# Rolling the middle steps of an unrolled attention schedule into a hardware loop

## The chip, the cores and the metric

The kernel runs on one core of one Trainium2 chip. The metric is the device time of one execution in microseconds; the kernel is written in Bass, in which every engine has an instruction stream of its own, and the streams meet only through semaphores. The engines are called PE (TensorE; PEld is its weight load), DVE (VectorE), ACT (ScalarE), POOL (GpSimd) and SP (SyncE, which here only issues transfers). A q behind a name (PEldq, SPq) is the sequencer of the engine: waits, register operations, branches and transfers' issues.

## What is computed

Two transformer layers over 16 sequences of 256 tokens with 128 features, float32. Cut to the parts that matter:

```python
# layer 0: differential attention, causal, 16 heads of width 8 (values 16 wide)
att = softmax(mask(q1 @ k1.T * s)) - lam * softmax(mask(q2 @ k2.T * s))
y   = headnorm(att @ v) * (1 - LAMBDA_INIT)
out = y @ c_w
# layer 1: attention over a window of 128 tokens, 16 heads of width 8
out = softmax(window(q @ k.T) / sqrt(8)) @ v @ wo.T + bo
# each layer also: top-2 of 8 experts (128 -> 512 -> 128, gelu) on the same
# normalised tokens; the kernel gates: x = x + out * silu(experts' mix)
```

## The kernel before

`build` runs four stages for each layer, each a block in which every engine has its own program: `build_layernorm`, `build_router`, `build_experts`, `build_attention`. Between the blocks the engines meet. In the profile attention lies from about 232 to 692 us (layer 0) and from about 942 to 1254 us (layer 1).

`build_experts` (from line 573) goes through 71 tiles of 128 tokens with a schedule that is partly a loop: a first turn of 8 tiles written out, then `eng.Fori(0, 7)` with 8 tiles in its body (line 619), then two turns written out. Its waits go through two helpers: `wait` (line 604), a plain `wait_ge`, and `lone_wait` (line 609), a `wait_ge` followed by an increment of the semaphore `passed` (line 613), that nobody waits for.

`build_attention` (from line 762) treats one sequence (batch b) a step. Every engine's program is `schedule(eng, body)` (line 916), which calls `body(step, r)` in Python for the 21 steps -3 to 17, so all steps are written out. `r` is the step modulo 4 and picks one of `DEEP` = 4 stacks and one of two buffers elsewhere. The steps overlap: in step s the engines project q and k of batch s+3, split them in three bf16 pieces (DVE, L1402 to L1408) and spread them into the stack by 12 transfers (SP, L1052), compute the row maxima of batch s+1 or s+2 (`scores_for_max` on PE, L1112 and L1113, `search` on DVE, L1420), exponentiate the scores of batch s (`scores` on PE, L1112 and L1113 too, `exp` on ACT, L1309), weigh the values (PE, L1203 and L1206, copied by L1314), turn and divide (L1214, L1341, L1469), and finish batch s-1 (head norm on POOL, L946 to L977; the experts' rows are fetched by L987 and mixed by L996 and L999) and batch s-2 (PE turns the rows at L1222 and projects them at L1238, POOL gates and adds at L1008 and L1010).

A step has `UNITS` = 12 units in layer 0, 6 in layer 1. In each unit PE fills two banks for the maxima (`s_bank`, `s_free` says that DVE has read one) and two for the probabilities (`t_bank`, `t_free` says that ACT has read one), in `both_scores` (line 1168): for each of the two banks it first waits for `s_free` of `s_bank[i]` and `t_free` of `t_bank[i]`, then issues the matmuls of both in turn. `ORDER` says in which unit the other uses of PE come; they share the two banks `G`, for which `general` waits on `g_free`. `use(step, name)` counts these uses, so that each wait has its value. `has(step, name)` says whether a step at the edge has a part at all; steps 2 to 12 have all.

The row maxima go back as shift rows: PE turns them (L1229), ACT copies (L1349), DVE splits (L1442), SP writes them into the stack (L1058), and the scores of that batch wait for `shift_in`. Waits in attention go through `wait` (line 910; its semaphore instructions show as L913): `if value > 0: eng.wait_ge(s, value)`. All values are Python integers.

Of the kernel before, what the change touches and what calls it, by code (L numbers as in the profile page):

```python
# [18 lines left out]
QB = SEQ // P  # L19
# [742 lines left out]
def build_attention(nc, R, D, layer):  # L762
# [43 lines left out]
    def has(step, name):  # L806

        if name.startswith("qk"):
            return 0 <= step + 3 <= LAST
        if name == "split":  # L810
            return 0 <= step + SPLIT_AHEAD <= LAST
        if name in ("v", "shift"):
            return 0 <= step + 1 <= LAST
        if name in ("last", f"turn{A - 1}0", f"turn{A - 1}1"):
            return 0 <= step - 1 <= LAST
        if name in ("rows", "out"):
            return 0 <= step - 2 <= LAST
        return 0 <= step <= LAST

    def maxima_of(step, n):  # L820

        batch, m = (step + 1, n + AHEAD) if n + AHEAD < UNITS else (step + 2, n + AHEAD - UNITS)
        if not 0 <= batch <= LAST:
            return None
        return batch, m

    def use(step, name):

        before = sum(has(t, n) for t in range(-3, step) for n in NAMES)
        return before + sum(has(step, n) for n in NAMES[:NAMES.index(name)])  # L830

    with ExitStack() as ctx:
# [34 lines left out]

        v_clear, v_ones = sem("v_clear"), sem("v_ones")
# [38 lines left out]
        def bank_of(step, name):  # L907
            return G[use(step, name) % 2]

        def wait(eng, s, value):  # L910

            if value > 0:
                eng.wait_ge(s, value)  # L913


        def schedule(eng, body):

            for step in range(-3, LAST + 3):
                body(step, step % 4)
# [6 lines left out]
        def _(pool):  # L926
            def copy_tokens(step, b, p):


                if step >= 0:  # L930
                    wait(pool, g_full, use(step - 1, "v") + 1)
                nc.gpsimd.tensor_copy(xb[p][:], R.xnT[:, bass.ds(b * SEQ, SEQ)]).then_inc(xb_ready, 1)  # L932

            def head_variance(b):

                n = [0]

                def link(ins):
                    n[0] += 1
                    ins.then_inc(norm_chain, 1)  # L940
                    wait(pool, norm_chain, b * NORM_LINKS + n[0])
                y0, y1, sqv = (t[:].rearrange("p q h d -> p (q h) d") for t in (*y, sq))
                diff = y1

                wait(pool, divided, b * A + A)
# [12 lines left out]
            def head_norm(b):  # L958

                n = [NORM_LINKS - 3]  # L960

                def link(ins):
                    n[0] += 1
                    ins.then_inc(norm_chain, 1)
                    wait(pool, norm_chain, b * NORM_LINKS + n[0])
# [4 lines left out]
                wait(pool, rstd_ready, b + 1)  # L970
# [5 lines left out]
                wait(pool, refined, b + 1)  # L976
                nc.gpsimd.tensor_tensor(out_rows[:].rearrange("p q (h d) -> p (q h) d", d=VD), diff, wide(rstd[:]), ALU.mult).then_inc(rows_ready, 1)  # L977

            def fetch_ffn(b):


                nc.gpsimd.tensor_copy(slot[:].rearrange("p (t k) -> p t k", k=TOPK), R.slot[:, bass.ds(b * QB, QB), :]).then_inc(slot_ready, 1)
                wait(pool, slot_ready, b + 1)
                for t in range(QB):
                    for k in range(TOPK):
                        i = t * TOPK + k
                        nc.gpsimd.indirect_dma_start(chosen_y[t][k][:], None, D["list_out"],  # L987
                                                     bass.IndirectOffsetOnAxis(slot[:, i:i + 1], 0)).then_inc(gathered, 16)

            def mix_ffn(b):  # L990

                wait(pool, gathered, (b + 1) * (16 * QB * TOPK))
# [4 lines left out]
                wait(pool, mix_chain, b * 6 + 4)  # L997
                for t in range(QB):
                    nc.gpsimd.tensor_tensor(ffn[:, t, :], chosen_y[t][0][:], chosen_y[t][1][:], ALU.add).then_inc(mix_chain, 1)  # L999
                wait(pool, mix_chain, b * 6 + 6)  # L1000
                pool.sem_inc(ffn_ready, 1)

            def gate(step, b):

                tiles = bass.ds(b * QB, QB)
                wait(pool, g_free, use(step, "out") + 1)
                wait(pool, silu_ready, b + 1)
                nc.gpsimd.tensor_tensor(s_rows[:], s_rows[:], silu[:], ALU.mult).then_inc(times_g, 1)  # L1008
                wait(pool, times_g, b + 1)
                nc.gpsimd.tensor_tensor(R.x[:, tiles, :], R.x[:, tiles, :], s_rows[:], ALU.add).then_inc(gated, 1)  # L1010
# [23 lines left out]
        def _(sp):  # L1034
            def fill_pieces(step, b, r, piece):

                pieces = pieces_of[r % 2]
                if piece == 0:
                    wait(sp, t_full, (b - 3) * BANKS)
                    wait(sp, stacked, b * LOADS)  # L1040
                    wait(sp, g_free, use(step, "qk1") + 1)
                elif piece == 1:
                    wait(sp, split_chain, b * 2 + 2)
                else:
                    wait(sp, pieces_ready, b + 1)
# [8 lines left out]
            def fill_shift(b, r):  # L1054
                wait(sp, shift_p_ready, b + 1)
                for c in range(SPLITS):
                    dst = stack[r % DEEP][SHIFT_ROW + c:P:HALF].rearrange("p h (a t) s -> p h a t s", t=2)[:, :, 0:A, 0, :]
                    sp.dma_start(dst, shift_p[:, c, :]).then_inc(shift_in, 16)  # L1058

            def store(b):  # L1060

                wait(sp, gated, b + 1)
# [22 lines left out]
        def _(pe):  # L1085
            def general(step, name):

                wait(pe, g_free, use(step, name) - 1)
# [79 lines left out]
            def both_scores(step, r, n, i):  # L1168
# [3 lines left out]
                if ahead:  # L1172
# [3 lines left out]
                    wait(pe, s_free, b * BANKS + (2 * m + i - 1))  # L1176
                if now:
# [3 lines left out]
                    wait(pe, t_free, step * BANKS + (2 * n + i - 1))  # L1181
# [6 lines left out]
            def weigh(b, p, g, part):  # L1188

                a, group = divmod(g, 2)  # L1190
                if part == 0:
                    pe.wait_ge(t_free, b * BANKS + 6 * (g + 1))

                    wait(pe, y_free, b * GROUPS + (g - 1))
# [37 lines left out]
            def project_out(step):  # L1232

                bank = general(step, "out")
                wait(pe, g_free, use(step, "rows") + 1)
# [41 lines left out]
        def _(act):  # L1277
# [4 lines left out]
            def copy_qk(step, r, b, i):  # L1282
                pieces = pieces_of[(r + 3) % 2]
                if i == 0:
                    wait(act, pieces_ready, b)
                    wait(act, stacked, (b - 1) * LOADS)
# [10 lines left out]
            def copy_v(step, p):  # L1297

                wait(act, weighed, step * (2 * GROUPS))
# [3 lines left out]
            def exp(b, n):  # L1303
                if n % 3 == 0:

                    wait(act, weighed, b * (2 * GROUPS) + 2 * (n // 3 - 1))
# [9 lines left out]
            def log_stat(b):  # L1316
# [3 lines left out]
                wait(act, rstd_log, b + 1)  # L1320
                nc.scalar.activation(rstd[:], rstd[:], ACT.Exp, scale=-0.5).then_inc(rstd_ready, 1)

            def sigmoid_ffn(b):
# [3 lines left out]
                wait(act, silu_chain, b * 2 + 1)  # L1327
                nc.scalar.activation(silu[:], silu[:], ACT.Ln, bias=1.0).then_inc(silu_chain, 1)
                wait(act, silu_chain, b * 2 + 2)
# [6 lines left out]
            def copy_turned(step, b, a, qb):  # L1336

                if qb == 0:
                    wait(act, divided, (b - 1) * A + a + 1)
# [3 lines left out]
            def copy_shift(step, r, b):  # L1343

                wait(act, shift_in, b * SHIFTS)
# [4 lines left out]
                if layer:  # L1350


                    wait(act, divided, b - 2)
# [42 lines left out]
        def _(dve):  # L1396
# [13 lines left out]
            def search(b, n):  # L1410
# [3 lines left out]
                if n == 0:  # L1414
                    wait(dve, shift_ready, b)
# [33 lines left out]
            def divide(step, b, r, a):  # L1449
# [11 lines left out]
                if layer == 0:  # L1461
                    link(nc.vector.reciprocal(rsum, w[:, :, :, VD]))
                    if a == 0:

                        wait(dve, norm_chain, b * NORM_LINKS - (NORM_LINKS - 1))
                    else:
                        wait(dve, rows_ready, b)
# [131 lines left out]
```

## Time and profile before

| | |
|---|---|
| median of 3 runs (lowest to highest) | 1255.49 us (1251.15 to 1258.66) |
| the profiled execution's own time | 1255.49 us |
| its span | 1253.8 us |
| granted TensorE clock, mean | 0.919 |
| busy: PE, DVE, ACT, POOL | 1037.9, 807.3, 794.7, 631.1 us |
| instructions in the trace | 34791 |

The span runs from the first to the last instruction of the profiled execution. Busy times leave out waits, register operations and branches, though the trace has them. "Idle before" is time in which the engine had nothing to run, with the instruction that ended it. A matmul of 256 columns has a modelled length; what PE gets through is better read from starts than from lengths. Clock 1.00 is 2.4 GHz, 0.50 is 1.2 GHz.

### The profile page before, as it was taken

To read this page: it belongs to the slowest core of one execution; us is meant where nothing else is said; L and a number is where in the kernel's file an instruction comes from. 1 tells how busy PE (TensorE), PEld (TensorE's weight loads), DVE (VectorE), ACT (ScalarE), POOL (GpSimd) and SP (SyncE) were. 2 spreads that over 40 slices of the span, in tenths; PEclk is the share of its full clock that TensorE was granted. 3 is DMA by queue.
4 is the path that set the end of the run, shared out by engine and by line. 5 is a ranking of instruction groups with operands and counts; after the bars stand their busy time and mean duration, and the time that the engine had idled before them with its cause. 6 is when DMAs were issued, how large, how long until landed. Compare 5 with 4: busy or idle time off the path is not lost. (4 is left out here: it accounts for less than half of the span.)

```text
span 1253.8 us, 34791 instructions
## 1 busy us (share of the span) xinstructions
PE 1037.9 (83%) x12376; PEld 788.5 (63%) x12376; DVE 807.3 (64%) x1668; ACT 794.7 (63%) x1892; POOL 631.1 (50%) x918
## 2 busy tenths in 40 slices
PE   3439999589999999999899552599995999999995
PEld 3339999446666556656566352599993566666663
DVE  4686566287777777777784148655654676777761
ACT  4755656317888778788888443366551576777773
POOL 6156555010666665666666632655530334555554
PEclk9999999769999999999999855699995799999998
DMA  6502223232223344222330043122222223322210
GB/s 170 147 10 70 67 69 69 73 84 73 62 61 66 77 85 79 62 62 62 69 65 12 9 135 84 30 70 67 70 61 53 70 65 78 78 74 65 74 48 24
DMA packets 144599, 86.22 MB, mean 69 GB/s; under 512 B 16547, under 2 KB 138037, under 8 KB 144469
## 3 DMA queue, kind: packets, MB, share of 16 engines
q1 hardware_dynamic: 135828, 66.72, 21.7%
q0 software_dynamic: 8640, 17.71, 5.8%
q8 instruction: 88, 1.44, 0.5%
q14 instruction: 43, 0.34, 0.1%
HBM read 30.06 MB, written 15.60 MB: 36 GB/s over the span
## 5 line engine op out<-in xcount | busy, mean ns | idle before, releaser
L1420 DVE TENSOR_REDUCE at_maxima<-ps 128x2 f32<-128x512 f32 (+1 forms) x576 | 370.3, 682 | 158.9 <-PE ps L1113 158.1
L1309 ACT ACTIVATE at_probs<-ps 128x512 f32<-128x512 f32 x576 | 316.8, 599 | 53.5 <-PE ps L1113 50.4
L1112 PE MATMUL ps<-tables 64*128 64x256 bf16 (+1 forms) x2304 | 224.9, 257 | 68.8 <-DVE at_maxima L1420 37.7
L1113 PE MATMUL ps<-stack 62*128 62x256 bf16 (+3 forms) x3072 | 254.6, 251 | 0.0
L717 ACT ACTIVATE ex_hid<-ps,ex_w 128x128 f32<-128x128 f32 x568 | 162.5, 369 | 119.9 <-PE ps L690 113.2
L646 POOL DMA_INDIRECT ex_rows<-xn_rows,ex_ids_now x142 | 143.9, 1013 | 111.3 <-PE ps L681 68.8
L1112 PEld LDWEIGHTS ps<-tables 64*128 64x128 bf16 x2304 | 86.7, 95 | 165.9 <-DVE at_maxima L1420 102.6
L750 DVE COPY ex_w<-weights 128x1156 f32 x142 | 109.2, 769 | 104.7 <-issue 103.7
L1113 PEld LDWEIGHTS ps<-stack 62*128 62x128 bf16 (+1 forms) x3072 | 159.4, 98 | 10.5
L987 POOL DMA_INDIRECT at_chosen_y<-list_out,at_slot x128 | 139.5, 1090 | 41.0 <-issue 29.0
L690 PE MATMUL ps<-ex_rowsT,ex_w 128*128 128x128 f32 x1136 | 154.8, 280 | 0.0
L701 PE MATMUL ps<-ex_w,ex_hid 128*128 128x128 f32 x1136 | 150.6, 276 | 1.2 <-DVE ex_result L758 1.2
L690 PEld LDWEIGHTS ps<-ex_rowsT,ex_w 128*128 128x128 f32 x1136 | 141.0, 195 | 1.2
L701 PEld LDWEIGHTS ps<-ex_w,ex_hid 128*128 128x128 f32 x1136 | 138.7, 193 | 1.5 <-issue 1.5
L1203 PE MATMUL ps<-at_probs,at_v 128*32 128x256 f32 x1536 | 124.5, 396 | 3.0 <-ACT at_probs L1309 3.0
L1008 POOL TENSOR_TENSOR at_s_rows<-at_s_rows,at_silu 128x256 f32<-128x256 f32 x32 | 23.3, 727 | 159.6 <-ACT at_s_rows L1361 159.6
L1206 PE MATMUL ps<-at_probs,at_v 128*32 128x128 f32 x1536 | 78.1, 276 | 0.0
L1206 PEld LDWEIGHTS ps<-at_probs,at_v 128*32 128x32 f32 x1536 | 50.5, 111 | 34.1 <-issue 1.8
L1094 PE MATMUL ps<-xnT,wqk 128*128 128x256 f32 x192 | 62.4, 442 | 9.5 <-POOL at_v L1016 9.4
L932 POOL COPY at_xb<-xnT 128x256 f32<-128x256 f32 x32 | 14.0, 437 | 105.0 <-PE ps L1104 53.1
L1314 ACT COPY at_weighed_t<-ps 128x512 f32<-128x512 f32 x96 | 56.7, 591 | 9.5 <-PE ps L1206 6.2
L1214 PE MATMUL ps<-ident,at_weighed_t 128*128 128x128 f32 x384 | 61.4, 282 | 0.1
(188 smaller groups left out, 1505.6 us busy)
## 6 DMA issues: line engine op xcount, KB each, us to landing
stack<-at_pieces SPq DMA_DIRECT2D x192, 128.0 KB, 3.3
stack<-at_pieces SPq DMA_DIRECT2D x192, 64.0 KB
list_out<-ex_result SPq DMA_DIRECT2D x142, 64.0 KB, 1.5
weights<-in_L_w SPq DMA_DIRECT2D x4, 1024.0 KB, 5.7
weights<-in_L_w SPq DMA_DIRECT2D x16, 256.0 KB, 6.5
xn_rows<-xn SPq DMA_DIRECT2D x8, 512.0 KB, 3.7
ex_rows<-xn_rows,ex_ids_now POOLq DMA_INDIRECT x142
x<-in_L_attn_x SPq DMA_DIRECT2D x4, 512.0 KB, 6.2
```

Source lines behind the costliest of these rows:

```text
L646: nc.gpsimd.indirect_dma_start(rows[q][:], None, D["xn_rows"], bass.IndirectOffsetOnAxis(ids[:, q:q + 1], 0)).then_inc(loaded[q], 16)
L690: last = nc.tensor.matmul(hid_ps[q % 2][:, hb * P:(hb + 1) * P], w[q][:, W1 + hb * P:W1 + (hb + 1) * P], rowsT[q % 2][:], start=True, stop ...
L701: last = nc.tensor.matmul(out_ps[q % 2][:, 0:C], hid[q % 2][:, hb, :], w[q][:, W2 + hb * C:W2 + (hb + 1) * C], start=(hb == 0), stop=(hb = ...
L717: last = nc.scalar.activation(hid[q % 2][:, hb, :], hid_ps[q % 2][:, hb * P:(hb + 1) * P], gelu, bias=w[q][:, B1 + hb:B1 + hb + 1])
L750: nc.vector.tensor_copy(w[q][:], weights[:, bass.ds(e, 1), :].rearrange("p o w -> p (o w)"))
L987: nc.gpsimd.indirect_dma_start(chosen_y[t][k][:], None, D["list_out"], bass.IndirectOffsetOnAxis(slot[:, i:i + 1], 0)).then_inc(gathered, 16)
L1112: return nc.tensor.matmul(fine(bank, j), R.eye[tile, j, :], mask[tile], start=(j == 0), stop=True, skip_group_check=(j > 0))
L1113: return nc.tensor.matmul(bank[:, j - 2, :], left(j - 2)[tile], right(j - 2)[tile], start=False, stop=True, skip_group_check=True)
L1203: nc.tensor.matmul(strip, v[p][:, 0, h, :], pr[:, part, at:at + SEQ], start=True, stop=False)
L1206: last = nc.tensor.matmul(strip[:, P:SEQ], v[p][:, 1, h, :], pr[:, 2, at:at + P], start=False, stop=True)
L1309: nc.scalar.activation(probs[:, (n // 3) % 2, n % 3, i * 512:(i + 1) * 512], t_bank[i], ACT.Exp, scale=SCALE).then_inc(t_free, 1)
L1420: nc.vector.tensor_reduce(by_half[:, h0:h0 + heads, a], s_bank[i].rearrange("p (m k) -> p m k", k=P * (late + 1)), AX.X, ALU.max).then_inc ...
```

## The change

In `build_attention` alone, both layers. `schedule` writes out steps -3 to 1, runs steps 2 to 9 as a hardware loop of two turns with four steps in its body, and writes out steps 10 to 17. In the loop `step` is an expression of the loop's register, so that every value that depends on it (waits' values, the batch's place in `xnT`, `x`, `slot`, `gate` and the output) is computed at run time; `has`, `maxima_of`, `use` and `bank_of` learn to deal with such a step. Most waits become `lone_wait`, in the loop and outside of it.

```diff
     def has(step, name):
 
+        if not isinstance(step, int):
+            return True
...
+    FIRST_FULL = 2
+    TURNS = (LAST - 2 - FIRST_FULL) // 4
...
-        if not 0 <= batch <= LAST:
+        if isinstance(batch, int) and not 0 <= batch <= LAST:
             return None
...
     def use(step, name):
 
-        before = sum(has(t, n) for t in range(-3, step) for n in NAMES)
-        return before + sum(has(step, n) for n in NAMES[:NAMES.index(name)])
+        if isinstance(step, int):
+            before = sum(has(t, n) for t in range(-3, step) for n in NAMES)
+            return before + sum(has(step, n) for n in NAMES[:NAMES.index(name)])
+        return step * USES + (use(FIRST_FULL, NAMES[0]) - FIRST_FULL * USES + NAMES.index(name))
...
+        passed = R.passed
...
         def bank_of(step, name):
-            return G[use(step, name) % 2]
+            return G[use(step if isinstance(step, int) else FIRST_FULL, name) % 2]
 
         def wait(eng, s, value):
 
-            if value > 0:
+            if not (isinstance(value, int) and value <= 0):
                 eng.wait_ge(s, value)
 
+        def lone_wait(eng, s, value):
+
+            if not (isinstance(value, int) and value <= 0):
+                eng.wait_ge(s, value)
+                eng.sem_inc(passed, 1)
 
         def schedule(eng, body):
 
-            for step in range(-3, LAST + 3):
+            for step in range(-3, FIRST_FULL):
+                body(step, step % 4)
+            with eng.Fori(0, TURNS) as j:
+                for r in range(4):
+                    body(j * 4 + (FIRST_FULL + r), (FIRST_FULL + r) % 4)
+            for step in range(FIRST_FULL + 4 * TURNS, LAST + 3):
                 body(step, step % 4)
...
@@ both_scores, on PE
-                    wait(pe, s_free, b * BANKS + (2 * m + i - 1))
+                    lone_wait(pe, s_free, b * BANKS + (2 * m + i - 1))
...
-                    wait(pe, t_free, step * BANKS + (2 * n + i - 1))
+                    lone_wait(pe, t_free, step * BANKS + (2 * n + i - 1))
```

Everywhere else too `wait(` becomes `lone_wait(` with the same semaphore and value: on POOL the waits of `copy_tokens`, of the links of `head_variance` and `head_norm` and those on `divided`, `rstd_ready`, `refined`, `slot_ready`, `gathered`, `mix_chain`, `g_free`, `silu_ready` and `times_g`; on SP all waits of `fill_pieces`, `fill_shift` and `store`; on PE `general`, `y_free` in `weigh` and the second wait of `project_out`; on ACT those on `pieces_ready`, `stacked`, `weighed` (in `copy_v` and `exp`), `rstd_log`, `silu_chain`, `divided` and `shift_in`; on DVE those on `shift_ready`, `norm_chain` and `rows_ready`. Waits written as `wait_ge` in the code stay as they are, with values that are registers in the loop.

## Rows read from the trace of the kernel before

**Rows 1.** The page's first part: busy us (share), instructions.
```profile
PE 1037.9 (83%) x12376; PEld 788.5 (63%) x12376; DVE 807.3 (64%) x1668; ACT 794.7 (63%) x1892; POOL 631.1 (50%) x918
```

**Rows 2.** Stretches: length, busy of PE, PEld, DVE, ACT, POOL, clock, DMA.
```profile
388.53:415.76 27.23, 24.99 (x398) 16.35 (x398) 20.91 (x36) 21.88 (x47) 17.78 (x26) 1.00 0.34 69
1029.30:1045.40 16.10, 15.08 (x207) 10.43 (x207) 12.14 (x25) 11.85 (x30) 8.56 (x14) 1.00 0.30 78
```

**Rows 3.** Timeline of PE, one layer-0 step: start, us, operation [idle before].
```profile
406.05 0.38 PE L1112 MATMUL ps<-tables 64*128 64x256 bf16 x4 [0.44 <-ACT at_probs L1309]
...
413.24 0.29 PE L1112 MATMUL ps<-tables 64*128 64x128 bf16 x4 [0.77 <-DVE at_maxima L1420]
...
420.33 0.39 PE L1112 MATMUL ps<-tables 64*128 64x256 bf16 x4
...
425.95 0.29 PE L1112 MATMUL ps<-tables 64*128 64x128 bf16 x4
```

**Rows 4.** Timeline of PE, one layer-1 step.
```profile
1041.31 0.40 PE L1112 MATMUL ps<-tables 64*128 64x256 bf16 x4 [0.35 <-DVE at_maxima L1420]
...
1054.60 0.39 PE L1112 MATMUL ps<-tables 64*128 64x256 bf16 x4 [0.67 <-DVE at_maxima L1420]
```

**Rows 5.** The page's DMA parts: packets, MB, share; issues, landing.
```profile
q8 instruction: 88, 1.44, 0.5%
...
stack<-at_pieces SPq DMA_DIRECT2D x192, 128.0 KB, 3.3
```

**Rows 6.** Attention's wait line, same step: ns, first and last start.
```profile
L913 PEldq EVENT_SEMAPHORE  x34: 51/51/51, 405.9 to 431.1; - x34
```

**Rows 7.** Timeline of 0.5 us, all engines.
```profile
408.99 0.67 DVE L1420 TENSOR_REDUCE at_maxima<-ps 128x4 f32<-128x512 f32 x1
...
409.71 0.11 PEld L1112 LDWEIGHTS ps<-tables 64*128 64x128 bf16 x4 [0.38 <-DVE at_maxima L1420]
```

**Rows 8.** Waits (L913, L613) and register operations (L612), short stretches.
```profile
L913 PEldq EVENT_SEMAPHORE  x1: 51/51/51, 405.9 to 405.9; - x1
...
L913 PEldq EVENT_SEMAPHORE  x2: 51/51/51, 433.7 to 433.8; - x2
...
L613 PEldq EVENT_SEMAPHORE  x2: 51/51/51, 144.0 to 144.1; - x2
...
L612 PEldq ALU_OP  x1: 32/32/32, 144.3 to 144.3; - x1
```

**Rows 9.** Timeline of all engines around L977.
```profile
411.09 1.62 POOL L975 TENSOR_TENSOR at_rstd<-at_rstd,at_stat 128x32 f32<-128x32 f32 x1
...
412.52 1.27 DVE L1420 TENSOR_REDUCE at_maxima<-ps 128x2 f32<-128x512 f32 x2
412.78 1.06 POOL L977 TENSOR_TENSOR at_out_rows<-at_y,at_rstd 128x512 f32<-128x512 f32 x1
...
415.06 0.44 PE L1222 MATMUL ps<-ident,at_out_rows 128*128 128x128 f32 x2
```

**Rows 10.** Who POOL waited for: us in total, times, longest.
```profile
POOL ex_rows L646 <- POOL ex_ids_now L642: 26.9, 29, 1.0
...
POOL at_chosen_y L987 <- POOL at_slot L982: 11.8, 32, 0.5
...
POOL at_slot L982 <- POOL at_ffn L999: 2.5, 15, 0.2
```

**Rows 11.** The loop line of the experts, PE's branch.
```profile
L619 PEldq COMPARE_BRANCH  x14: 76/208/226, 117.5 to 920.2; - x14
```

**Rows 12.** The DMA view's queues, 117 to 209 us, experts' loop.
```profile
q0 software_dynamic: 1543, 3.15, 14.2%
q1 hardware_dynamic: 6912, 3.15, 12.0%
```

**Rows 13.** Stretches, first and last of four (others: 1057.75, 1091.88).
```profile
992.90:996.30 3.40, 3.15 (x32) 1.81 (x32) 1.38 (x2) 1.50 (x3) 2.86 (x8) 0.50 0.38 96
...
1126.02:1129.43 3.41, 3.41 (x34) 1.80 (x34) 2.42 (x4) 1.57 (x3) 0.47 (x1) 0.50 0.57 151
```

More of the change, by code:

```diff
@@ L927, in copy_tokens @@
             def copy_tokens(step, b, p):
-                if step >= 0:
-                    wait(pool, g_full, use(step - 1, "v") + 1)
+                if not isinstance(step, int) or step >= 0:
+                    lone_wait(pool, g_full, use(step - 1, "v") + 1)
                 nc.gpsimd.tensor_copy(xb[p][:], R.xnT[:, bass.ds(b * SEQ, SEQ)]).then_inc(xb_ready, 1)
@@ L990, in mix_ffn @@
             def mix_ffn(b):
-                wait(pool, gathered, (b + 1) * (16 * QB * TOPK))
+                lone_wait(pool, gathered, (b + 1) * (16 * QB * TOPK))
                 for t in range(QB):
@@ L1054, in fill_shift @@
             def fill_shift(b, r):
-                wait(sp, shift_p_ready, b + 1)
+                lone_wait(sp, shift_p_ready, b + 1)
                 for c in range(SPLITS):
@@ L1060, in store @@
             def store(b):
-                wait(sp, gated, b + 1)
+                lone_wait(sp, gated, b + 1)
                 sp.dma_start(D["out"][bass.ds(b * QB, QB)].rearrange("t p c -> p t c"), R.x[:, bass.ds(b * QB, QB), :]).then_inc(stored, 16)
@@ L1086, in general @@
             def general(step, name):
-                wait(pe, g_free, use(step, name) - 1)
+                lone_wait(pe, g_free, use(step, name) - 1)
                 return bank_of(step, name)
@@ L1192, in weigh @@
                     pe.wait_ge(t_free, b * BANKS + 6 * (g + 1))
-                    wait(pe, y_free, b * GROUPS + (g - 1))
+                    lone_wait(pe, y_free, b * GROUPS + (g - 1))
                 pr = probs[:, g % 2]
@@ L1234, in project_out @@
                 bank = general(step, "out")
-                wait(pe, g_free, use(step, "rows") + 1)
+                lone_wait(pe, g_free, use(step, "rows") + 1)
                 for qb in range(QB):
@@ L1284, in copy_qk @@
                 if i == 0:
-                    wait(act, pieces_ready, b)
-                    wait(act, stacked, (b - 1) * LOADS)
+                    lone_wait(act, pieces_ready, b)
+                    lone_wait(act, stacked, (b - 1) * LOADS)
                 bank = bank_of(step, f"qk{i}")
@@ L1297, in copy_v @@
             def copy_v(step, p):
-                wait(act, weighed, step * (2 * GROUPS))
+                lone_wait(act, weighed, step * (2 * GROUPS))
                 act.wait_ge(g_full, use(step, "v") + 1)
@@ L1304, in exp @@
                 if n % 3 == 0:
-                    wait(act, weighed, b * (2 * GROUPS) + 2 * (n // 3 - 1))
+                    lone_wait(act, weighed, b * (2 * GROUPS) + 2 * (n // 3 - 1))
                 for i in range(2):
@@ L1338, in copy_turned @@
                 if qb == 0:
-                    wait(act, divided, (b - 1) * A + a + 1)
+                    lone_wait(act, divided, (b - 1) * A + a + 1)
                 act.wait_ge(g_full, use(step, f"turn{a}{qb}") + 1)
@@ L1343, in copy_shift @@
             def copy_shift(step, r, b):
-                wait(act, shift_in, b * SHIFTS)
+                lone_wait(act, shift_in, b * SHIFTS)
                 act.wait_ge(g_full, use(step, "shift") + 1)
@@ L1350, in copy_shift @@
                 if layer:
-                    wait(act, divided, b - 2)
+                    lone_wait(act, divided, b - 2)
                     by_head = zero_exp[r % DEEP][:].rearrange("p (g h j) -> p h g j", h=2, j=2)
@@ L1414, in search @@
                 if n == 0:
-                    wait(dve, shift_ready, b)
+                    lone_wait(dve, shift_ready, b)
                 for i in range(2):
```

42 lines of the change are left out of this document (21 added, 21 removed).

## The prediction

> **What bounds the kernel now.** I read the page first [rows 1]: PE is busy for 83% of the span, more than any other engine. The edit is inside the two attention stages alone, so the second view is the table of stretches [rows 2]. A middle step of layer 0 takes 27.23 us, with PE busy for 24.99 of them; a middle step of layer 1 takes 16.10, PE busy for 15.08, both at granted clock 1.00. Both stages run at PE's pace plus a few handoffs. Whatever makes PE start later at a handoff costs time; what stays inside another engine's idle time doesn't.
>
> The timeline of one layer-0 step shows where PE stands still [rows 3]: 0.44 us behind ACT, 0.77 behind the row-maximum search L1420 on DVE, and the waits for that search at 420.33 and 425.95, which come just as PE gets there. A layer-1 step has a stop of 0.67 us behind the search, and one of 0.35 ahead of its first block, where it also needs the shift rows from a DMA [rows 4].
>
> **The change, part by part.**
>
> *1. Less code.* Steps 2 to 9 of each layer become two turns of a four-step loop: LAST is 15, so TURNS is 11 // 4 = 2. The program gets shorter by four steps of 21 a layer, and each engine takes one backward branch a layer. I count no gain for the shorter program: the instruction queue took 0.5% of the transfer engines' time [rows 5], and neither step above stops for code.
>
> *2. Waits that stand alone, in all steps.* Before, the first wait of an instruction rides on it; only a second one is an instruction of its own on PE's sequencer, 34 in a layer-0 step [rows 6]. `lone_wait` adds an increment, so every such wait stands alone, and what follows isn't queued until it has passed. In `both_scores` the wait on `s_free` rode on the first matmul; now two standing waits come ahead of it.
> What does that cost at a stop? Riding: DVE's search ends at 408.99 + 0.67 = 409.66 and PE loads weights at 409.71, 0.05 us [rows 7]. Standing: the wait starts at 405.9, the matmul behind it at 406.05 [rows 3, 8], 0.1 to 0.15. Two standing waits start 0.1 apart where nothing holds them, in attention with a whole bank fill between them, and in the experts' loop [rows 8]. So two in a row cost 0.2 to 0.35 in place of 0.05; of the extra 0.15 to 0.3 I take 0.2. Below lies nothing, if PE still had queued work; above 0.3.
> How often in a step? Where DVE works without a pause (two searches from 412.52, no idle time noted before them [rows 9]) a later start of PE fits under DVE's work, and only the last stop of such a run moves what follows. In layer 0 I see three runs: those that end at 413.24, 420.33 and 425.95. That is 3 x 0.2 = 0.6 us a step. In layer 1 the stop of 0.67 counts, and the shift wait overlaps it: 0.25. Over the 8 unrolled steps of each layer: 4.8 + 2.0 = 6.8 us.
>
> *3. Register values, in the 8 rolled steps.* Each wait now compares with a register that is computed just ahead of it. The experts' loop does the same: two waits at 144.0 and 144.1, the register operation at 144.3, 0.03 us long [rows 8]. Between the two waits of a bank fill it adds some 0.1: 0.3 us a stop, 0.9 a step in layer 0. Layer 1: 0.45, as SP computes too before it sends the shift rows. 8 x 0.9 + 8 x 0.45 = 10.8 us. Bounds: no more than part 2's (6.8) if the values are computed ahead of the stop, 0.2 an operation from above, 15.
>
> *4. POOL's chains.* What can be late is `rows_ready`: L977 ends at 412.78 + 1.06 = 413.84, PE reads at 415.06, 1.2 us of slack [rows 9]. A link goes from 0.07 (L977 behind L975, 411.09 + 1.62) to 0.17 (2.5 us over 15 waits of L982, behind a standing wait). The indirect DMA behind its index copy goes from 11.8 / 32 = 0.37 to the experts' 26.9 / 29 = 0.93 [rows 10]. Ten links and one DMA: 10 x 0.1 + 0.56 = 1.6 us, 0.4 more than the slack. PE's own delay by then (0.4 to 0.6) covers it in the unrolled steps; if that cover were gone it would be 0.4 a step. In the rolled ones the register work comes on top, and PE's sequencer has less lead: 0.25 a step, 2 us; bounds 0 and 5. The links of ACT and DVE are few and lie under queued work: nothing; bare, some 0.1 a step.
>
> *5. The backward branch.* In the experts' loop it costs PE 0.21 us [rows 11]. But that body is short: over 92 us of that loop the queues of the DMA view hold no instruction load, so it stays on chip [rows 12]. Here PE issues 398 + 398 + 34 instructions in a layer-0 step [rows 2, 6], 3300 in four steps before any addition, in loads of 1.44 MB / 88 = 16.4 KB. If the first must be fetched again, PE waits for a transfer; the nearest row, 128 KB of `stack`, lands in 3.3 us [rows 5]. So a branch lies between 0.2 and 3.5 us. I take 2.5, nearer to the fetch, as the body is many times the experts'. Two: 5 us.
> The Trainium skill (Runtime: NRT & Kernel Launch, Instruction fetch mechanics) says that a taken branch whose target isn't in the sequential window forces a fetch, and that PE's instruction memory holds 2048. By that the fetch comes; if it did not hold here, the two branches would be 0.4 us and the sum 4.6 less. No run before the change shows which.
>
> The sum: 6.8 + 10.8 + 2 + 5 = 24.6 us on the profiled execution's 1255.5, which is also the median of the runs shown (1.7 of it lie around the span of 1253.8): **1280 us**.
>
> **The rivals.**
>
> *A. All hidden.* PE has queued work at most standing waits, the body stays on chip, and the rest fits in the 2.2 idle us of a step. For it: PE waits at a handful of places only. Against it: at those places nothing is queued. What is left is 0.1 a step and the branches, some 3.5 us: 1259.
>
> *B. PE's sequencer becomes the bound in the rolled steps of layer 0.* A step has 24 bank fills with two waits and two values each, and some 15 waits and 25 values for the rest: 63 x 0.15 + 73 x 0.1 = 17 us of 27.2. The 796 weight loads and matmuls come on top. A fill went by between two waits 0.1 apart [rows 8], which says that they issue at next to nothing; it decides from (27.2 - 17) / 796 = 0.013 us each on. At 0.017 a rolled step is 3.4 us longer: 27 in place of the 9.2 that layer 0 has in parts 3 and 4, and some 7 more in layer 1, which then stands near its own bound: 1280 + 25 = 1305.
> The Trainium skill (same page and section) gives sequencers an issue floor of about 20 cycles an instruction, which would make B the outcome; the two waits with a fill between them speak against charging it to matmuls.
>
> *C. The clock falls more often.* In layer 1 the granted clock is 0.50 for 3.4 us four times after 992 [rows 13], the last three where both stops of a step stand close together; each costs half of 3.4, 1.7 us. Longer stops may bring it in nearly every step of layer 1: 10 more x 1.7 = 17 us on the forecast: 1297. Layer 0 has held 1.00 with a stop of 0.77; at 1.0 it might not.
>
> *D. Faster.* The half-clock stretches depend on where the stops fall. If the new step length moves them apart, the four go, 4 x 1.7 = 6.8 us, and with the standing waits hidden and no fetch the time is 1248.5. It decides only where the added waits come to less than 0.5 us in all. Nothing in the profile makes both likely.
>
> **How the numbers follow.** Forecast 0.56, A 0.12, B 0.13, C 0.14, D 0.05. The forecast's own range is 1266 to 1294: from half the handoffs and no fetch (11 us) to 0.3 a stop and 3.5 a branch. The range for all reaches down to A and up past B: 1259 to 1308. About 0.5%, 6 us, is what a measurement of this kernel can tell from no change. Faster by more is D, 0.05; within it A, 0.12; slower the rest, 0.83.
>
> **What would show it.** PE's standing waits on the helpers' lines rise from 34 to about 60 a layer-0 step. Unrolled steps of layer 0 take 27.8 us, rolled ones 28.4. One gap of 2 to 3 us on PE stands in the middle of each attention stage, at step 6, with instruction loads in it. POOL's chain grows by 1.6 us. I am wrong if rolled and unrolled steps take the same time (then values cost nothing), if both stay at 27.2 (A), or if rolled steps of layer 0 exceed 30 (B). Many stretches of layer 1 at clock 0.50 would be C.

## The result, and the profile after

The changed kernel takes 1298.06 us (median of 4 runs, 1295.64 to 1299.53), the kernel before 1253.32 beside it: a ratio of 1.0351, with a 95% interval of 1.0307 to 1.0394. That is 44.7 us slower, where 24.6 were forecast; the stated range reached to 1308. The profiled execution of the changed kernel took 1300.3 us, with a span of 1298.1.

The page of the changed kernel, its first part and PE's instruction loads (queue q8):

```profile
PE 1056.3 (81%) x12376; PEld 799.9 (62%) x12376; DVE 809.4 (62%) x1668; ACT 799.4 (62%) x1892; POOL 613.1 (47%) x918
...
q8 instruction: 96, 1.57, 0.5%
```

Beside [rows 1, 5]: as many matmuls, PE busy 18 us longer, and eight more instruction loads of PE, though the program is shorter by four steps a layer.

To see where the 44.3 us between the spans lie, I cut both traces at the same events: attention's first matmul; the first and last of the 16 first shift transposes (L1229 before, L1247 after, one a step); attention's last matmul. That gives, for each layer, a fill, fifteen steps and a drain, with everything between the two attention stages as one stretch. Columns as in [rows 2]. Before:

```profile
233.65:272.94 39.29, 27.35 (x152) 17.01 (x153) 21.45 (x32) 6.54 (x13) 3.65 (x6) 0.59 0.33 84
272.94:671.94 399.00, 365.42 (x5752) 237.93 (x5750) 308.90 (x516) 314.75 (x659) 236.59 (x354) 0.99 0.31 68
671.94:720.56 48.62, 32.27 (x404) 20.54 (x402) 6.23 (x13) 29.10 (x65) 31.78 (x54) 0.89 0.05 12
720.56:944.88 224.32, 169.86 (x1374) 164.93 (x1373) 135.03 (x346) 111.82 (x340) 106.14 (x108) 0.80 0.27 73
944.88:970.93 26.05, 16.43 (x80) 9.36 (x81) 11.96 (x23) 4.88 (x12) 0.26 (x1) 0.57 0.24 61
970.93:1215.16 244.23, 232.14 (x3001) 157.35 (x3001) 178.03 (x362) 174.82 (x408) 116.58 (x193) 0.95 0.27 70
1215.16:1245.80 30.64, 23.78 (x248) 15.68 (x248) 5.41 (x16) 17.94 (x43) 16.93 (x29) 0.94 0.12 32
```

After:

```profile
232.92:273.93 41.01, 27.98 (x153) 17.29 (x153) 21.71 (x32) 6.76 (x13) 3.66 (x6) 0.61 0.32 80
273.93:697.99 424.06, 376.00 (x5752) 244.96 (x5751) 309.65 (x516) 318.05 (x659) 218.57 (x352) 0.98 0.26 64
697.99:750.88 52.89, 32.52 (x403) 20.80 (x402) 6.01 (x13) 29.10 (x65) 31.43 (x56) 0.86 0.05 12
750.88:976.34 225.46, 170.66 (x1374) 165.83 (x1373) 135.05 (x346) 111.83 (x340) 106.51 (x108) 0.80 0.27 72
976.34:1002.57 26.23, 16.30 (x81) 9.18 (x81) 11.88 (x22) 4.88 (x12) 0.26 (x1) 0.51 0.23 60
1002.57:1252.60 250.03, 233.13 (x3001) 158.37 (x3001) 178.90 (x362) 175.66 (x408) 116.58 (x193) 0.95 0.26 68
1252.60:1289.88 37.28, 29.56 (x247) 18.18 (x248) 5.74 (x16) 18.27 (x43) 16.95 (x29) 0.75 0.10 26
```

(Layer 0's attention runs to 723 us in the kernel before, where its last POOL operation ends, not to the 692 given in the description of that kernel.) So layer 0 has +1.7 us in its fill, +25.1 in its steps, +4.3 in its drain; layer 1 +0.2, +5.8 and +6.6; the stretch between +1.1; and -0.5 lie outside the seven. Single steps after, between two first shift transposes: layer 0 rolled, with the backward branch, unrolled (twice); layer 1 rolled and with the branch:

```profile
411.83:440.14 28.31, 25.61 (x398) 16.75 (x395) 20.93 (x36) 22.04 (x47) 16.17 (x27) 1.00 0.28 69
440.14:475.86 35.72, 27.69 (x399) 17.81 (x395) 21.13 (x36) 22.38 (x47) 16.16 (x27) 0.90 0.22 55
589.44:617.67 28.23, 25.60 (x398) 16.75 (x394) 20.92 (x36) 22.06 (x47) 16.45 (x27) 1.00 0.27 69
617.67:646.78 29.11, 25.72 (x398) 16.79 (x395) 21.04 (x36) 22.07 (x47) 16.49 (x27) 1.00 0.28 66
1083.92:1100.21 16.29, 15.57 (x213) 10.77 (x209) 12.17 (x26) 12.37 (x29) 8.48 (x15) 1.00 0.29 77
1100.21:1121.69 21.48, 18.09 (x213) 11.92 (x209) 12.44 (x26) 12.59 (x29) 8.49 (x15) 0.84 0.23 58
```

Three things stand out beside the 27.23 and 16.10 of [rows 2]. A layer-0 step is mostly 1.0 to 1.3 us longer whether it is rolled or not; a layer-1 step 0.2. The step with the branch pays 35.72 - 28.31 = 7.4 us in layer 0 and 21.48 - 16.29 = 5.2 in layer 1. And both drains have grown. The sequencer lines of the helpers in the rolled step 532.70 to 561.00 (the waits L927, the values L926), and then the loop line L933 over the whole span (ns min/median/max):

```profile
L927 PEldq EVENT_SEMAPHORE  x63: 51/51/51, 533.1 to 560.2; - x63
```
```profile
L926 PEldq ALU_OP  x32: 32/32/32, 533.5 to 560.4; - x32
```
```profile
L933 PEldq COMPARE_BRANCH  x4: 79/1970/4077, 446.8 to 1175.2; - x4
...
L933 ACTq COMPARE_BRANCH  x4: 40/45/50, 447.8 to 1177.2; - x4
...
L933 DVEq COMPARE_BRANCH  x4: 50/56/74, 449.3 to 1175.8; - x4
```

PE's standing waits went from 34 [rows 6] to 63. A branch costs ACT and DVE 0.04 to 0.07 us; PE's longest takes 4.08, where the experts' took 0.21 [rows 11]. What PE does meanwhile, in the timeline of layer 0:

```profile
451.57 0.29 PE L1130 MATMUL ps<-tables 64*128 64x128 bf16 x4 [3.91 <-issue]
...
454.69 0.39 PE L1131 MATMUL ps<-stack 64*128 64x256 bf16 x1 [2.23 <-issue]
```

It stands still twice: for 3.91 us behind the branch, and 0.9 us of work later for 2.23 more, in the middle of a bank fill that has no wait in it. In the 10 us around this (446 to 456) the instruction queues are at work. The runs tell whose they are: with PE's waits all alone q8 has 96 loads wherever PE is in the loop and 91 wherever PE is written out, whatever the others do, so q8 is PE's and q14 the others'.

```profile
q8 instruction: 2, 0.03, 1.6%
q14 instruction: 2, 0.02, 0.7%
```

The two loads of q8 are on record at 448.0 and 452.0: PE goes on 3.6 and 2.7 us after them, and the second is recorded only after PE has run again. That is why I call both gaps waits for code.

Around the gaps the granted clock is 0.50 for 6.8 us, in layer 0 and in layer 1; and for 13.7 us in the drain of layer 1:

```profile
452.40:459.20 6.80, 4.57 (x42) 2.54 (x45) 1.82 (x4) 2.26 (x5) 0.00 (x0) 0.50 0.26 66
1107.80:1114.60 6.80, 5.39 (x50) 3.16 (x50) 1.82 (x3) 1.97 (x4) 0.00 (x0) 0.50 0.25 64
1257.90:1271.60 13.70, 13.70 (x98) 7.54 (x97) 0.00 (x0) 6.34 (x14) 5.65 (x11) 0.50 0.09 25
```

The step rows split the branch's price. Layer 0: PE is busy 27.69 - 25.61 = 2.1 us more (the same matmuls at half clock) and stands 5.3 us more. Layer 1: 2.5 more busy, 2.7 more standing.

### The profile page after: what moved, and what is told of

It is laid out like the page before. It is cut to its first block and busy times, and to the rows that moved or that the text cites. A ratio compares the mean times of both kernels' runs of the same rounds, so it can differ in the third digit from the quotient of the medians.

```text
span 1298.1 us, 38266 instructions
## 1 busy us (share of the span) xinstructions
PE 1056.3 (81%) x12376; PEld 799.9 (62%) x12376; DVE 809.4 (62%) x1668; ACT 799.4 (62%) x1892; POOL 613.1 (47%) x918
## 5 line engine op out<-in xcount | busy, mean ns | idle before, releaser
L1327 ACT ACTIVATE at_probs<-ps 128x512 f32<-128x512 f32 x576 | 321.3, 598 | 68.9 <-PE ps L1131 64.6
L1131 PE MATMUL ps<-stack 62*128 62x256 bf16 (+3 forms) x3072 | 260.2, 251 | 2.9 <-issue 2.9
L1130 PEld LDWEIGHTS ps<-tables 64*128 64x128 bf16 x2304 | 89.5, 95 | 187.4 <-issue 156.3
L1131 PEld LDWEIGHTS ps<-stack 62*128 62x128 bf16 (+1 forms) x3072 | 162.4, 98 | 13.6 <-issue 3.4
L1005 POOL DMA_INDIRECT at_chosen_y<-list_out,at_slot x128 | 129.6, 1012 | 55.3 <-issue 29.3
L1112 PE MATMUL ps<-xnT,wqk 128*128 128x256 f32 (+1 forms) x192 | 64.0, 450 | 9.6 <-POOL at_v L1034 9.4
L950 POOL COPY at_xb<-xnT 128x256 f32<-128x256 f32 (+1 forms) x32 | 12.9, 402 | 102.9 <-PE ps L1119 54.3
```

Source lines behind the costliest of these rows:

```text
L1130: return nc.tensor.matmul(fine(bank, j), R.eye[tile, j, :], mask[tile], start=(j == 0), stop=True, skip_group_check=(j > 0))
L1131: return nc.tensor.matmul(bank[:, j - 2, :], left(j - 2)[tile], right(j - 2)[tile], start=False, stop=True, skip_group_check=True)
L1327: nc.scalar.activation(probs[:, (n // 3) % 2, n % 3, i * 512:(i + 1) * 512], t_bank[i], ACT.Exp, scale=SCALE).then_inc(t_free, 1)
```

## The experiments

Each was timed beside the kernel before on the same chip, with 4 to 8 timed runs; its ratio is to that kernel. W stands for my first reading of the trace above: the standing waits make the steps longer, chiefly on PE, and the branch costs by itself. In the kernels with a written-out loop the lines stand up to four further down than in the changed one.

**The loop written out again, all waits alone.**

```diff
-            schedule(pe, body)          # and pool, sp, act, dve
+            schedule(pe, body, rolled=False)
```

> The loop of both layers is written out again; every wait that the change made stand alone still stands alone. W (the standing waits cost all of the steps, the backward branch costs by itself): steps 2 to 9 of layer 0 stay at 28.3 us, as the unrolled ones do in the changed kernel; both branches' 7.3 + 5.1 us go, and the time is 1298 - 12 = 1286, or 1279 if the half-clock stretch at the end of layer 1 goes too. F (the forecast: register values cost 0.3 to 0.9 a step): steps 2 to 9 of layer 0 fall to 27.8 or less, and the time to 1298 - 12 - 9 = 1277.

Measured: 1288.99 us, ratio 1.0281 (1.0221 to 1.0341). The step that had the branch:

```profile
439.41:467.64 28.23, 25.60 (x398) 16.74 (x394) 20.93 (x36) 21.98 (x47) 16.46 (x27) 1.00 0.27 69
```

Both branch prices are gone and the steps stay at 28.24: W. With everything else standing alone, register values cost about 0.1 us a step (rolled steps without the branch take 28.30 to 28.51 in the changed kernel), and F falls. The kernel gains 9.1 us, not 12.6. Layer 0's drain is 57.0 us here against 52.9, with PE busy 5 us longer at a lower clock, and layer 1's steps take 248.9 in all against 250.0, since 28.6 us of them lie at half clock in place of 23.9. The whole time moves with such stretches, so the price of a branch is read from the step that has it. This kernel has 91 instruction loads of PE: three of the eight more come with the standing waits, five with the loop.

**The loop, with PE's five waits riding.**

```diff
-                lone_wait(pe, g_free, use(step, name) - 1)
+                wait(pe, g_free, use(step, name) - 1)
...
-                    lone_wait(pe, s_free, b * BANKS + (2 * m + i - 1))
+                    wait(pe, s_free, b * BANKS + (2 * m + i - 1))
```

> The loop stays, and the five waits of PE ride again on what follows them; POOL, ACT, DVE and SP keep theirs alone. W (PE's standing waits make layer 0's steps longer): layer-0 steps return to 27.2, the branches stay: 1298 - 18 = 1280. P (POOL's chain or another engine's waits make them longer): layer-0 steps stay near 28.3 and the time at 1295 to 1298. V (register values cost on PE): steps between, 27.6 to 27.9, 1288.

Measured: 1287.77, ratio 1.0258 (1.0212 to 1.0305). A rolled layer-0 step is 27.93 us, not 27.2: W fails in this form. V has the right number, but as the run of POOL alone shows below, for the wrong reason. The branches stay, 4.5 us in layer 0 (32.46) and 8.0 in layer 1 (24.08).

**PE's waits alone, no loop.**

```diff
-                lone_wait(pool, norm_chain, b * NORM_LINKS + n[0])   # and all others but PE's
+                wait(pool, norm_chain, b * NORM_LINKS + n[0])
```

> The kernel before with only PE's five waits standing alone, no loop. W: layer-0 steps 28.2 to 28.4, layer-1 steps 16.3, nothing in the drain of layer 0: 1253 + 15 x 1.1 + 3 = 1273. P: layer-0 steps 27.2, 1255.

Measured: 1278.60, ratio 1.0191 (1.0149 to 1.0233). A layer-0 step is 27.98, a layer-1 step 16.35, and the drain of layer 0 stays at 48.3. That is 0.75 a step, two thirds of what W wanted. The time is all the same some 5 us above W's 1273. A part of that is in layer 1's steps, which spend 31.9 us at half clock here, 25.4 before.

**POOL's waits alone, no loop.**

```diff
-                lone_wait(pe, g_free, use(step, name) - 1)   # and all others but POOL's
+                wait(pe, g_free, use(step, name) - 1)
```

> The kernel before with only POOL's waits standing alone, no loop. W: the steps keep 27.2 and 16.1, hidden by 1.2 us of slack; the drain of layer 0, where POOL works alone, gets the 4.3 us that the changed kernel shows there: 1257. P: layer-0 steps 28.2 and 1270.

Measured: 1270.83, ratio 1.0124 (1.0088 to 1.0160). A layer-0 step is 27.93, P's side, and the time is P's. The timeline of such a step has a wait on PE that the kernel before doesn't have:

```profile
556.56 0.25 POOL L997 TENSOR_TENSOR at_rstd<-at_rstd,at_stat 128x32 f32<-128x32 f32 x1 [0.18 <-POOL at_stat L995]
...
556.99 1.54 POOL L999 TENSOR_TENSOR at_out_rows<-at_y,at_rstd 128x512 f32<-128x512 f32 x1 [0.18 <-POOL at_rstd L997]
...
558.67 0.63 PE L1244 MATMUL ps<-ident,at_out_rows 128*128 128x128 f32 x4 [0.70 <-POOL at_out_rows L999]
```

PE stands 0.70 us for `rows_ready`, for which it had 1.2 us of slack [rows 9]: from the two, the chain has become some 1.9 us later. Each link shown starts 0.18 behind the one before. In the drain of layer 0 the waits view gives, first before (671.94 to 726.56), then with POOL's waits alone (682.21 to 742.47), then for the changed kernel (697.99 to 756.88); total, times, longest:

```profile
PE ps L1222 <- POOL at_out_rows L977: 12.6, 3, 11.8
```
```profile
PE ps L1244 <- POOL at_out_rows L999: 16.9, 3, 13.3
```
```profile
PE ps L1240 <- POOL at_out_rows L995: 16.2, 3, 13.6
```

In the drain nothing covers POOL: 4.3 and 3.6 us go straight into PE's wait. With PE's waits alone the same wait is 11.8 us.

**One turn of the loop.**

```diff
-    TURNS = (LAST - 2 - FIRST_FULL) // 4
+    TURNS = 1
```

> The changed kernel with TURNS = 1: steps 2 to 5 are the loop's only turn, no branch goes backward, steps 6 to 17 are written out. B (the branch backward, with the fetch behind it, is what step 6 pays): step 5 to 6 takes 28.3 us in layer 0 and 16.3 in layer 1, and the time is that of the unrolled kernel, 1286 to 1289. X (coming out of a loop, its counter and register set-up cost too): 2 us or more stay at the end of the turn in each layer, 1293.

Measured: 1291.28, ratio 1.0282 (1.0257 to 1.0308). The step behind the turn takes 28.38 in layer 0 and 16.29 in layer 1: B. A loop that never goes back costs nothing at its end; the backward branch does. The time is 2 us above B's range, with layer 1's steps at 250.9 us in all and 30.7 of them at half clock.

**PE's program alone written out, and the reverse.** First:

```diff
-            schedule(pe, body)
+            schedule(pe, body, rolled=False)
```

> The changed kernel, with PE's program alone written out; POOL, ACT, DVE and SP keep their loops. I (PE's own instruction fetch is the whole edge): no gap at step 6, 1286 to 1289. O (the other four engines' fetches stop them for 2 to 4 us as well, and PE then waits for them): 2 to 4 us stay at step 6 of each layer, 1292 to 1296.

Measured: 1292.82, ratio 1.0289 (1.0249 to 1.0329). The step is 29.48 in layer 0 and 16.29 in layer 1. The time is in O's range; the steps say I for layer 1, where 38.7 us at half clock keep the time up, and in layer 0 1.2 us stay. The timeline there shows ACT behind its own branch:

```profile
451.09 1.08 ACT L1331 ACTIVATE at_probs<-ps 128x512 f32<-128x512 f32 x2 [2.92 <-issue]
```

The reverse:

```diff
-            schedule(pool, body)        # and sp, act, dve, not pe
+            schedule(pool, body, rolled=False)
```

> The reverse: PE alone keeps its loop, the others are written out. I: the gaps of 3.9 and 2.2 us in layer 0 and of 2.7 in layer 1 stay, 1296 to 1301. O: the edge shrinks to some 3 us a layer, 1292 to 1295.

Measured: 1307.27, ratio 1.0386 (1.0337 to 1.0435), above both theories; but one of the four runs took 1296.95, which is I's, and three 1307.2 to 1307.9. The profile is of one of the three. The branch steps are 36.19 and 21.46, the changed kernel's 35.72 and 21.48 again, with this loop line:

```profile
L937 PEldq COMPARE_BRANCH  x4: 79/1935/4437, 447.8 to 1183.2; - x4
```

So PE alone makes the whole price, and the others' fetch lies under it. Of the 8 us by which its span is above the changed kernel's, most is layer 1: its steps take 256.6 us in place of 250.0, of which 37.5 at half clock in place of 23.9. That this is also what parts its slow runs from the one at 1296.95 is likely, as the granted clock is 0.906 in the three and 0.912 in the one, but only one of them has a profile.

**The two waits of both_scores alone, no loop.**

```diff
-                    wait(pe, s_free, b * BANKS + (2 * m + i - 1))
+                    lone_wait(pe, s_free, b * BANKS + (2 * m + i - 1))
...
-                    wait(pe, t_free, step * BANKS + (2 * n + i - 1))
+                    lone_wait(pe, t_free, step * BANKS + (2 * n + i - 1))
```

> The kernel before with only the two waits of both_scores (s_free, t_free) standing alone, no loop; PE's other three ride. S (two standing waits ahead of every bank fill are PE's whole share): layer-0 steps 27.95 as with all five, 1276 to 1278. G (the waits of general, weigh and project_out carry part of it): layer-0 steps 27.5, 1265 to 1270.

Measured: 1276.01, ratio 1.0166 (1.0141 to 1.0191), 27.96 a step: S. Put side by side matmul by matmul with the kernel before, the 0.7 us lie in few places: 0.18 at one stop behind the search (0.60 there before, 0.78 now), 0.14 and 0.08 at two more, and twice 0.16 to 0.2 where no engine is waited for, since a second fill follows hard on a short one. Before and after at the first such place:

```profile
556.04 0.39 PE L1112 MATMUL ps<-tables 64*128 64x256 bf16 x4
556.17 0.49 PE L1113 MATMUL ps<-stack 64*128 64x256 bf16 x6
556.46 0.39 PE L1112 MATMUL ps<-tables 64*128 64x256 bf16 x4
```
```profile
565.41 0.38 PE L1134 MATMUL ps<-tables 64*128 64x256 bf16 x4
565.54 0.47 PE L1135 MATMUL ps<-stack 64*128 64x256 bf16 x6
566.00 0.38 PE L1134 MATMUL ps<-tables 64*128 64x256 bf16 x4
```

From fill to fill 0.42 us before and 0.59 now.

**PE's and POOL's waits alone, no loop.**

```diff
-                    lone_wait(sp, t_full, (b - 3) * BANKS)   # and all others of SP, ACT, DVE
+                    wait(sp, t_full, (b - 3) * BANKS)
```

> The kernel before, no loop, with PE's and POOL's waits standing alone and those of ACT, DVE and SP as before. T (these two engines are all of it): layer-0 steps 28.25 as in the unrolled kernel with every wait alone, 1285 to 1289. A (the links of ACT, DVE and SP carry the 0.3 us by which 28.25 is more than either engine's own 27.95): layer-0 steps 27.95, 1278 to 1281.

Measured: 1284.67, ratio 1.0252 (1.0199 to 1.0306), 28.00 a step: A. The time is near T's, and not for the steps: layer 0's drain is 6.5 us longer than before. PE's 0.75 and POOL's 0.70 don't add up; each hides the other. The 0.24 up to 28.24 are ACT's, DVE's and SP's.

**One of the two waits of both_scores, no loop.** The wait on `t_free` rides behind it.

```diff
-                    wait(pe, s_free, b * BANKS + (2 * m + i - 1))
+                    lone_wait(pe, s_free, b * BANKS + (2 * m + i - 1))
```

> The kernel before with one wait of both_scores standing alone, s_free; the wait on t_free behind it now rides on the matmul. PE has as many standing waits in a layer-0 step as before, 34. N (the number of standing waits ahead of a fill costs): 27.2, 1254. R (it costs that the wait for the search stands, 0.1 to 0.2 at each stop behind a search): layer-0 steps 27.5, 1260.

Measured: 1263.82, ratio 1.0069 (1.0046 to 1.0093), 27.48 a step: R. PE has 35 standing waits in such a step against 34 [rows 6]; that the wait for the search is among them costs 0.25 us.

**POOL's waits alone but for slot_ready, no loop.** Against the run of POOL alone:

```diff
-                lone_wait(pool, slot_ready, b + 1)
+                wait(pool, slot_ready, b + 1)
```

> POOL's waits alone as in the run of POOL by itself, but the wait on the copied indices (slot_ready) rides on the indirect DMA again. C (POOL's chain up to rows_ready is 1.95 us later than before and PE's slack is 1.2: 0.55 less lateness comes off one for one): layer-0 steps 27.93 - 0.55 = 27.4, 1262 to 1265. H (only the links behind the DMAs are late, the indices' wait is hidden in the wait for rstd): 27.93 stays, 1270.

Measured: 1264.40, ratio 1.0070 (1.0049 to 1.0091), 27.28 a step. C, and a little more: the 0.70 falls to 0.05. In the drain of layer 0 PE still waits 15.6 us for POOL's rows, 16.9 with POOL's waits all alone and 12.6 before, so most of that cost isn't the indices'.

**PE and POOL as before, the others in the loop with their waits alone.** Against the changed kernel:

```diff
-            schedule(pe, body)                                # and pool
+            schedule(pe, body, rolled=False)
...
-                lone_wait(pe, g_free, use(step, name) - 1)   # and all others of PE and POOL
+                wait(pe, g_free, use(step, name) - 1)
```

> PE and POOL written out with riding waits, as before; ACT, DVE and SP in the loop with their waits alone. Z (these three cost nothing, loop, register values and standing waits included): layer-0 steps 27.23, no gap at step 6, 1254 to 1256. Y (their links or their fetches lie on the path somewhere): 27.4 or more a step, or 1 us or more at step 6: 1260.

Measured: 1268.79, ratio 1.0106 (1.0070 to 1.0142). Y: 27.51 in an unrolled layer-0 step, and 28.22 in a rolled one, so here register values cost 0.7 us a step. The step with the branch takes 28.22 too, so no fetch of these three reaches PE. The step rows, rolled and unrolled:

```profile
522.02:550.25 28.23, 25.12 (x398) 16.35 (x394) 21.57 (x36) 21.95 (x47) 17.08 (x27) 1.00 0.27 69
578.48:605.99 27.51, 25.12 (x399) 16.36 (x395) 20.91 (x36) 21.89 (x47) 17.77 (x27) 1.00 0.29 71
```

DVE is busy 0.66 us longer with as many operations. The timelines show which one, rolled and then unrolled:

```profile
556.13 1.06 POOL L999 TENSOR_TENSOR at_out_rows<-at_y,at_rstd 128x512 f32<-128x512 f32 x1
...
556.42 1.85 DVE L1430 TENSOR_TENSOR at_pieces<-at_whole,at_pieces 128x1024 bf16<-128x1024 f32 x1
...
558.93 0.28 PE L1134 MATMUL ps<-tables 64*128 64x128 bf16 x4 [1.42 <-DVE at_maxima L1442]
...
584.35 1.61 POOL L997 TENSOR_TENSOR at_rstd<-at_rstd,at_stat 128x32 f32<-128x32 f32 x1
...
584.64 1.20 DVE L1430 TENSOR_TENSOR at_pieces<-at_whole,at_pieces 128x1024 bf16<-128x1024 f32 x1
...
586.50 0.29 PE L1134 MATMUL ps<-tables 64*128 64x128 bf16 x4 [0.77 <-DVE at_maxima L1442]
```

Unrolled, DVE's L1430 runs in 1.20 us, and POOL's L997, which takes 0.25 elsewhere, ends with it after 1.61. Rolled, DVE comes a little later against POOL, starts beside POOL's L999, and takes 1.85: 0.65 more. The search behind it is as much later, and PE's stop grows from 0.77 to 1.42. All eight rolled steps have these 1.85 us, and no unrolled one. Which engine's values bring DVE to that place later, no run isolates.

The changed kernel doesn't pay this. The same operation of DVE is its L1426, and it takes 1.20 in every middle step, rolled or not, as POOL's chain is so much later that it is POOL that waits:

```profile
510.54 1.20 DVE L1426 TENSOR_TENSOR at_pieces<-at_whole,at_pieces 128x1024 bf16<-128x1024 f32 x1
510.56 2.11 POOL L995 TENSOR_TENSOR at_out_rows<-at_y,at_rstd 128x512 f32<-128x512 f32 x1 [0.18 <-POOL at_rstd L993]
```

No experiment points to a version that beats the kernel before. A loop whose POOL and SP waits ride with register values wasn't tried.

## Why the prediction came out as it did

The sign and the range held; the forecast itself covered 24.6 of 44.3 us (spans). Of the mechanisms, standing waits on PE and the fetch behind the branch were right. Register values, the other engines' links and everything outside the steps were not. Step by step:

*1. Less code.* Nothing gained, as forecast. PE loads more code than before, 96 loads against 88, and not four steps' less a layer: the loop's body is fetched again in its second turn.

*2. Standing waits.* Forecast 0.6 us a layer-0 step and 0.25 in layer 1, from 3 stops x 0.2. PE's own share measured 0.75 and 0.25 (16.35 against 16.10): a good size, though part of it isn't at stops, but between fills with nothing to wait for, where I had counted nothing. The term that failed is "the links of ACT and DVE: nothing": with those of SP they are 0.24 on top. Unrolled steps came to 28.24 instead of 27.8.

*3. Register values.* The 0.9 us forecast for a rolled step in layer 0 holds 0.6 for the standing waits and 0.3 for the values. Measured, the values cost about 0.1 in the changed kernel. With POOL's 0.25 the forecast for a rolled step was 28.4, and it takes 28.30 to 28.51: that is luck, for the standing waits of all engines cost 1.0 and not 0.6, and the values and POOL's extra share next to nothing. The condition I had written for a miss, rolled and unrolled steps alike, came true, but its reading (then values cost nothing) holds for this kernel alone: with PE's and POOL's waits riding they cost 0.7 a step, where they bring DVE's L1430 behind POOL's L999. I had no such collision in the forecast. The changed kernel escapes it, since its POOL chain is late.

*4. POOL's chain.* Forecast 1.6 us later against 1.2 of slack, and so 0.4 a step if the cover were gone. Measured alone: some 1.9 later, 0.70 a step. That it is covered by PE's own delay was right for the steps (28.00 for both, 27.98 for PE alone). What failed is that I applied it to steps alone: in the drain of layer 0 PE waits for POOL anyway (12.6 us in the kernel before), so the later chain adds 3.6 to 4.3 us there.

*5. The backward branch.* Forecast 2.5 us each with 3.5 as the most, measured 7.4 and 5.2: the term furthest off, 7.6 us. The mechanism was right (PE's branch takes 4.08 us, a one-turn loop pays nothing, and with PE alone in the loop the price is as high). The step that failed is its size, from one landing time: in layer 0 PE waits for the first piece of code, runs through it in 0.9 us and waits 2.2 for the next, and around this the granted clock is 0.50 for 6.8 us, which is 2.1 to 2.5 of the price. Layer 1 has one gap, of 2.67 us, and the same 6.8 at half clock. The Trainium skill (Runtime: NRT & Kernel Launch, Instruction fetch mechanics) says that a taken branch out of the current window stalls for a fetch and that prefetch is purely sequential. The trace agrees, with gaps of 3.91 and 2.23 us on PE.

*The sum.* Steps without branches: 6.8 + 10.8 + 2 = 19.6 forecast, 17.7 + 0.6 = 18.3 measured, and that near only because two errors cancel. Layer 0 has 17.7 where 14.0 were forecast: 9.3 in its rolled steps, forecast 9.2, and 8.4 in the unrolled ones, forecast 4.8. Layer 1 has 0.6 where 5.6 were: a step costs 0.2, and apart from the branch's stretch its steps lie at half clock for 17.1 us, 25.4 before, which gives back most of it. Branches: 5 forecast, 12.6 measured. Everything outside the steps: nothing forecast, 13.4 measured. Of that, 4.3 lie in layer 0's drain, 3.6 of them behind POOL. 6.6 is layer 1's drain: PE there is busy 29.56 - 23.78 = 5.8 us longer with the same matmuls, and 18.3 us lie at clock 0.50, the 13.7 shown and 4.6 at the end, where the kernel before has 3.7 of its drain at that clock. It doesn't take the loop: one turn, PE written out and `s_free` alone, the last with no loop at all, have 15.8 to 16.6 us at half clock there, and `both_scores` alone has 4.1, with a drain of 30.8 us. What brings it about, no run isolates. The remaining 2.5 (+1.7 in the fill of layer 0, +1.1 between the layers, the ends) I can't assign.

*The rivals.* A fell: 28.2 a step. B fell: no step without a branch exceeds 29.2, and a rolled one has the 63 standing waits that B counts, but 32 values and not 73. C had the right cause in the wrong place: layer 1's steps spend 23.9 us at half clock, 25.4 before, not 17 us' worth more, but its drain pays. It matters for how single runs scatter too: with PE alone in the loop, 37.5 us of half clock in those steps make much of the 9 us by which that kernel is slower than the full change. D fell (its 1248.5 should be 1248.7 by its own terms).

## What to carry to other kernels

Before a wait is made to stand alone, look at every engine's chain and at every stage: where another wait covers it, it is nearly free, and in a drain that waits for that engine anyway, as layer 0's does for POOL, nothing hides it. Costs of several engines in one step don't add (0.75 and 0.70 gave 0.77). An edit that looks free in company, such as the register values here, has to be tried without that company too: it may shift one engine into another's way. A backward branch over thousands of PE instructions is priced as one or two waits for code and a stretch of half clock, not as one load: in the three kernels with PE in a two-turn loop it cost 4.5 to 8.0 us.

## What the runs showed of the hardware

- PE's backward branch takes 3.8 to 4.4 us in four-step bodies (six branches of three kernels); on the other engines the branch itself takes 0.04 to 0.07, though ACT then stood 2.92 us once with nothing to wait for.
- Code seems to come late with no branch too. In the unrolled step of 29.11 us, PE stops in mid-fill, and a load of its code is on record 3.0 us earlier, at 627.0:

```profile
629.98 0.28 PE L1131 MATMUL ps<-stack 62*128 62x256 bf16 x2 [0.69 <-issue]
```

Like stops stand in attention at 312.83 with one turn (0.84 us), at 605.35 with PE alone in the loop (0.49) and at 560.07 with `s_free` alone (0.74), each 2.5 to 3.1 us behind a load of PE's code. In all these kernels `s_free` stands alone on PE. The kernel before has none above 0.4, and the others in which it rides at most one of 0.44 away from a branch. Left aside here is a stop of 0.50 at one same place in layer 0's drain, which eight of the nine kernels with `s_free` alone have. No run tests whether the standing waits are the reason for either.
- DVE's and POOL's two-input operations hold each other up: DVE's L1430 took 1.85 us in place of 1.20 beside POOL's L999, POOL's L997 1.61 in place of 0.25 beside L1430. The Trainium skill (SBUF — State Buffer, SBUF: two separate sides) calls their shared port pair an exclusive lock that the first holds for its whole instruction. L1430, which starts 0.29 us behind L999, agrees, and so does L995 of the changed kernel, which starts 0.02 behind L1426 and takes 2.11 in place of 1.06. Who was first can't be told from L997's row: it starts 0.29 ahead of L1430, longer than the 0.25 that it takes elsewhere, and yet ends 0.12 behind it.
